# Residual chain of four layers: first layer with 512-column products and halved first weights, low-rank factors B on 64 rows, spills ahead of stores

**Profiler page.** One profiled execution on the slowest core, in us unless ns is written; L12 is line 12 of the kernel. 1 busy time (PEld: TensorE's weight loads), 2 busy tenths in 40 slices (PEclk: granted clock), 3 DMA queues, 4 the chain that ended last, 5 costly groups with the idle time before them and its releaser, 6 DMA issues.

```text
span 735.4 us, 12175 instructions
## 1 busy us (share of the span) xinstructions
PE 726.4 (99%) x4811; PEld 668.9 (91%) x4811; DVE 533.6 (73%) x594; ACT 433.5 (59%) x541; POOL 100.9 (14%) x193
## 2 busy tenths in 40 slices
PE   7999999999999999999999999999999999999998
PEld 6999998888999999888899999888889999988886
DVE  5798789957898997993747969582289799748022
ACT  5596766545598986545326948433358799643210
POOL 4000011131021101140530200000001112001010
PEclk9999999999999999999999999999999999999999
DMA  8997788598589879689999996735547898764542
GB/s 296 385 393 248 273 282 345 168 354 308 168 275 378 284 248 356 252 306 405 359 388 401 296 350 203 266 105 205 201 134 254 311 322 276 260 224 168 188 138 107
DMA packets 61548, 200.12 MB, mean 272 GB/s; under 512 B 7779, under 2 KB 15203, under 8 KB 61491
## 3 DMA queue, kind: packets, MB, share of 16 engines
q1 hardware_dynamic: 43666, 134.50, 51.9%
q0 software_dynamic: 17248, 64.32, 23.9%
q10 hardware_dynamic: 576, 0.52, 0.2%
HBM read 156.84 MB, written 42.47 MB: 271 GB/s over the span
## 4 chain that ended last, share of the span: by engine, by line
PE 94%; DMA 3%; SPq 1%; DVE 1%; issue 0%; ACT 0%
PE bank L1204 30%; PE bank L1205 29%; PE bank L1206 29%; PE bank L1273 4%; DMA w_lo_f<-w_dram 2%; PE bank L1280 2%; DVE w_lo L863 0%; SPq L366 0%; SPq L331 0%; ACT w_hi L585 0%; SPq L422 0%; DMA ids_sb<-ids_dram 0%; DVE lora_b L1014 0%; DVE val L1002 0%; DVE val L925 0%
## 5 line engine op out<-in xcount | busy, mean ns | idle before, releaser
L1204 PE MATMUL bank<-act,w_hi 128*128 128x256 f32 (+1 forms) x1472 | 466.0, 317 | 3.9 <-DVE w_lo L863 3.5
L1205 PE MATMUL bank<-act,w_hi 128*128 128x256 f32 (+1 forms) x1472 | 465.4, 316 | 0.0
L1206 PE MATMUL bank<-act,w_lo 128*128 128x256 f32 (+1 forms) x1472 | 464.7, 316 | 0.0
L1204 PEld LDWEIGHTS bank<-act,w_hi 128*128 128x128 f32 x1472 | 281.5, 191 | 21.6 <-DVE w_lo L863 3.9
L1206 PEld LDWEIGHTS bank<-act,w_lo 128*128 128x128 f32 x1472 | 281.5, 191 | 17.9
L1205 PEld LDWEIGHTS bank<-act,w_hi 128*128 128x128 f32 x1472 | 281.7, 191 | 15.8
L863 DVE TENSOR_TENSOR w_lo<-w_lo_f,w_hi 128x1024 fp32r<-128x1024 f32 x147 | 179.2, 1221 | 54.3 <-ACT w_hi L585 54.2
L585 ACT ACTIVATE w_hi<-w_lo_f 128x1024 fp32r<-128x1024 f32 (+1 forms) x151 | 155.7, 1033 | 67.7 <-PE bank L1206 27.0
L582 ACT ACTIVATE val<-bank,bias 128x512 f32<-128x512 f32 x96 | 64.1, 681 | 90.0 <-PE bank L1206 89.9
L910 DVE SCALAR_TENSOR_TENSOR w_lo_f<-w_lo_f,coeff_sb,aux 128x1024 f32<-128x1024 f32 x64 | 82.0, 1281 | 29.5 <-ACT w_lo_f L614 27.4
L585 ACT ACTIVATE act<-val 128x512 fp32r<-128x512 f32 (+1 forms) x120 | 71.2, 599 | 54.3 <-DVE val L1002 25.4
(11 more groups left out here) (46 smaller groups left out, 315.7 us busy)
## 6 DMA issues: line engine op xcount, KB each, us to landing
w_lo_f<-w_dram SPq DMA_DIRECT2D x91, 512.0 KB, 6.6
w_lo_f<-mask_dram SPq DMA_DIRECT2D x64, 512.0 KB, 4.5
kept_hi<-w_hi POOLq DMA_DIRECT2D x28, 512.0 KB, 6.8
kept_lo<-w_lo POOLq DMA_DIRECT2D x28, 512.0 KB, 8.5
aux<-w_dram POOLq DMA_DIRECT2D x32, 448.0 KB, 5.0
w_lo<-kept_lo SPq DMA_DIRECT2D x28, 512.0 KB, 3.6
w_hi<-kept_hi SPq DMA_DIRECT2D x28, 512.0 KB, 4.5
lora_b_f<-lb_dram SPq DMA_DIRECT2D x16, 512.0 KB, 6.3
```

The costliest lines, as they stand in the source:

```text
L1204: nc.tensor.matmul(dst, lhs_hi, moving_hi, start=start, stop=False, skip_group_check=more)
L1205: nc.tensor.matmul(dst, lhs_hi, moving_lo, start=False, stop=False, skip_group_check=more)
L1206: return nc.tensor.matmul(dst, lhs_lo, moving_hi, start=False, stop=stop, skip_group_check=more)
```

**Old kernel.**

| | before |
|---|---|
| median of 3 runs | 739.8 us (736.95 to 740.59) |
| profiled execution | 737.22 us |
| its span | 735.4 us |
| TensorE busy | 726.4 us (99%) |
| VectorE busy | 533.6 us (73%) |
| ScalarE busy | 433.5 us (59%) |
| GpSimd busy | 100.9 us (14%) |
| HBM read, written | 156.84 MB, 42.47 MB |
| B factors, loads | 16 of 512 KB |
| TensorE waits: for w_lo (L863), warm-up operand, first w_lo parts | 3.5, 2.0, 0.4 us |

**Reference program.**

```python
x = x + einsum('bsi,boi->bso', x, W0[ids0])                    # own weights per batch
x = x + (einsum('bti,oi->bto', x, W1) + b1
         + 2.0 * einsum('btr,bro->bto', einsum('bti,bir->btr', x, A1[ids1]), B1[ids1]))
x = x + (einsum('bsi,oi->bso', x, W2) + b2
         + coeff[:, None, None] * einsum('bsi,bio->bso', x, 2 * mask - 1))   # own mask per batch
x = x + (einsum('bsd,od->bso', x, W3) + b3
         + einsum('bsr,bor->bso', einsum('bsd,brd->bsr', x, A3[ids3]), B3[ids3]))
return x          # x: 8 x 256 x 1024, all float32; rank 16
```

**Change tried.** In the first layer the high and the low part of one batch's activations lie side by side, so that one matmul with the high weights streams both (512 columns, into a bank of its own for each batch), and a second adds the product of the low weights with the high part (256 columns) into the first half of that bank. A tile thus takes a pair of banks, four tiles are in flight instead of eight, and it is drained in two additions (`drain`, `drain_low`). The first two units are loaded and split in halves (before, the first in quarters and the second whole), and the second batch's x is loaded in pairs of tiles once the first half of the second unit is there. The factors B of both layers are loaded together as 64 rows (rank by batch), split in one copy and one subtraction for each layer, written to memory in eight copies each, and loaded back as the 128-row stack for both layers. In the fourth layer of the first group the spills come before the stores of the second and third quarter of the result, and the reloads after both.

```diff
+LORA_B_AT = {3: 8, 1: 9}
+COPIES = 4
+IN_PARTS = 2
...
+        bank_pairs = [ctx.enter_context(nc.psum_tensor(f"bank_pair{i}", [P, 2 * N], F32)) for i in range(4)]
+        banks = [bank_pairs[i // 2][:, i % 2 * N:(i % 2 + 1) * N] for i in range(8)]
-        kept_b = nc.dram_tensor("kept_b", [P, QUAD * D], F32, kind="Internal").ap()
+        kept_b = [nc.dram_tensor(f"kept_b{n}", [2, COPIES, RANK, QUAD * D], F32, kind="Internal").ap()
+                  for n in range(2)]
...
+        def both_parts(s, k, b):
+            return act[s][:, k * 2 * N + b * 2 * TOKENS:k * 2 * N + (b + 1) * 2 * TOKENS]
+        def factors(ap, layer, at):
+            n = 2 * at + (0 if layer == 3 else 1)
+            return ap[0:QUAD * RANK, n * D:(n + 1) * D]
+        def half_unit(ap, c):
+            return ap[:, c * UNIT // 2:(c + 1) * UNIT // 2]
+        def own_pair(t, h):
+            return bank_pairs[t % 4][:, :].rearrange("p (b h n) -> p b h n", b=PAIR, h=2)[:, :, h, :]
...
-            for c in range(FIRST_PARTS):
-                sp.dma_start(first_part(raw_slot(0), c), first_part(first_unit, c)).then_inc(
-                    part_loaded[c] if c < FIRST_PARTS - 1 else raw_loaded[0], 16)
-
-            for i in range(1, len(FIRST_UNITS) // PAIR):
-                load_unit(i, pick(w0, first_row * OT + FIRST_UNITS[i][0]))
+            for u in range(len(FIRST_UNITS) // PAIR):
+                src = pick(w0, first_row * OT + FIRST_UNITS[u][0])
+                if u < IN_PARTS:
+                    sp.dma_start(half_unit(raw_slot(u), 0), half_unit(src, 0)).then_inc(part_loaded[u], 16)
+                    sp.dma_start(half_unit(raw_slot(u), 1), half_unit(src, 1)).then_inc(raw_loaded[u], 16)
+                else:
+                    load_unit(u, src)
...
+            def keep_lora_b(g):
+                for n, layer in enumerate((3, 1)):
+                    pool.wait_ge(lora_b_lo, 2 * g + n + 1)
+                    for h in range(2):
+                        for c in range(COPIES):
+                            pool.dma_start(kept_b[layer // 2][h, c, :, :].rearrange("r (b d) -> (r b) d", b=QUAD),
+                                           factors(lora_b, layer, 1 - h).bitcast(F32)).then_inc(lora_b_kept, 16)
...
-            pool.wait_ge(part_loaded[FIRST_PARTS // 2 - 1], 16)
-            for k in range(KT):
-                pool.dma_start(first_tile(k, 1), x[KT + k, :, TOKENS:N]).then_inc(first_loaded[1][k], 16)
+            pool.wait_ge(part_loaded[1], 16)
+            for k in range(0, KT, 2):
+                pool.dma_start(val_tiles(k, 1)[:, :, TOKENS:N],
+                               x[KT + k:KT + k + 2, :, TOKENS:N].rearrange("k p n -> p k n")).then_inc(
+                    first_loaded[1][k], 16)
...
-            after = {AT["S1", 0]: (1, 1), AT["S4", 1]: (2, 2), AT["A22", 1]: (1, 2)}
             for i in range(PRODUCTS):
                 spill(3, i)
-                if i in after:
+                if i == AT["S1", 0]:
                     for n in range(HT):
-                        store(0, after[i], n)
...
+            for c in FINISHED[1:3]:
+                for n in range(HT):
+                    store(0, c, n)
+            for c in FINISHED[1:3]:
+                for n in range(HT):
+                    reload(0, c, n)
...
             # VectorE
-                tt(val_tile(o, j), own_bank(0, t)[:, :], val_tile(o, j), ALU.add).then_inc(own_drained, 1)
+                tt(by_batch(val_tile(o, j)), own_pair(t, 0), by_batch(val_tile(o, j)), ALU.add).then_inc(half_drained, 1)
+
+            def drain_low(g, t):
+                j, o = 1 - t // OT, t % OT
+                dve.wait_ge(half_drained, TILES * g + t + 1)
+                tt(by_batch(val_tile(o, j)), own_pair(t, 1), by_batch(val_tile(o, j)), ALU.add).then_inc(own_drained, 1)
...
             # TensorE
+            def two(dst, u, col, moving, moving_hi, start, stop):
+                lhs_hi = hi_slot(u)[:, col * P:(col + 1) * P]
+                lhs_lo = lo_slot(u)[:, col * P:(col + 1) * P]
+                nc.tensor.matmul(dst, lhs_hi, moving, start=start, stop=False)
+                return nc.tensor.matmul(dst[:, 0:TOKENS], lhs_lo, moving_hi, start=False, stop=stop)
...
-                        last = three(own_bank(layer, t)[:, b * TOKENS:(b + 1) * TOKENS], u,
-                                     (k - o) % KT if layer == 2 else k,
-                                     part(s, k % HT, 0)[:, b, :], part(s, k % HT, 1)[:, b, :],
-                                     n == 0, n == KT - 1)
+                        if layer == 0:
+                            last = two(banks[2 * (t % 4) + b], u, k, both_parts(s, k % HT, b),
+                                       part(s, k % HT, 0)[:, b, :], n == 0, n == KT - 1)
...
-        "lb1": np.tile(np.asarray(L1_cond_lora_Bs), (1, P // RANK, 1)),
+        "lb1": np.asarray(L1_cond_lora_Bs),
```

More of the change, by code:

```diff
@@ L224, in build @@
         first_split = sem("first_split")
-        part_loaded = [sem(f"part_loaded{c}") for c in range(FIRST_PARTS - 1)]
+        part_loaded = [sem(f"part_loaded{u}") for u in range(IN_PARTS)]
         part_hi = sem("part_hi")
@@ L319, in bank_sets, with own_bank @@
             return (banks[0:4], banks[4:8]) if layer == 1 else (banks[4:8], banks[0:4])
-        def own_bank(layer, t):
-            return banks[(t + (4 if layer == 2 else 0)) % 8]
+        def own_bank(t):
+            return banks[(t + 4) % 8]
+        def own_pair(t, h):
+            return bank_pairs[t % 4][:, :].rearrange("p (b h n) -> p b h n", b=PAIR, h=2)[:, :, h, :]
         @block.sync
@@ L355, in load_lora_a, with load_lora_b, reload_lora_b @@
                         lora_loaded, 16)
-            def load_lora_b(g, layer, table):
-                rows = rows_of(g, 1 + layer // 2, table.shape[0])
-                if layer == 1:
[L361 to L372, removed]
+            def load_lora_b(g):
+                if g:
+                    sp.wait_ge(lora_added, 4 * HT * 2 * g)
+                for layer, table in ((3, lb3), (1, lb1)):
+                    rows = rows_of(g, 1 + layer // 2, table.shape[0])
+                    for b in range(QUAD):
+                        sp.dma_start(factors(lora_b_raw, layer, 0)[b:QUAD * RANK:QUAD, :],
+                                     pick(table, rows[b])).then_inc(lora_b_loaded, 16)
+            def reload_lora_b(g, layer, b):
+                if layer == 1:
+                    sp.wait_ge(lora_b_kept, 2 * 2 * COPIES * 16 * (g + 1))
+                else:
+                    sp.wait_ge(lora_added, 4 * HT * (2 * g + 1))
+                sp.dma_start(lora_b[:, b * D:(b + 1) * D].bitcast(F32), kept_b[layer // 2].rearrange(
+                    "h c r n -> (h c r) n")[:, b * D:(b + 1) * D]).then_inc(lora_b_ready, 16)
             def load_own(g, i, rows):
@@ L443, in _ @@
                         load_shared_hi(g, 1, i - (RAW - HI))
+                    if i == RAW - 2:
+                        for b in range(QUAD):
+                            reload_lora_b(g, 1, b)
                 for i in range(OWN):
@@ L546, in _ @@
             pool.dma_start(kept_diag, aux_slot(0)).then_inc(diag_kept, 16)
-            for b in range(QUAD):
-                keep_lora_b(0, b)
+            keep_lora_b(0)
             for i in range(PRODUCTS):
@@ L571, in _ @@
                 reload(0, (2, 1), n)
-            for b in range(QUAD):
-                keep_lora_b(1, b)
+            keep_lora_b(1)
             masked_weights(1, 0)
@@ L684, in lora_a_part, with lora_b_part @@
                      lora_a_raw[:, :].rearrange("p (k r) -> p k r", r=RANK)).then_inc(lora_a_hi, 1)
[L686 to L694, removed]
+            def lora_b_part(g, layer):
+                act_e.wait_ge(lora_b_loaded, 2 * QUAD * 16 * (g + 1))
+                copy(factors(lora_b, layer, 1), factors(lora_b_raw, layer, 0), LORA_SCALE[layer]).then_inc(lora_b_hi, 1)
             def product_hi(g, layer, j):
@@ L718, in own_layer @@
                             merged_weight(g, i)
-                        if i == 2 * t + HI - 1 and t:
-                            if layer == 2:
-                                masked_drain(g, t - 1)
+                        if i == 2 * t + HI - 1 and t and layer == 2:
+                            masked_drain(g, t - 1)
                             result_hi(g, layer, t - 1)
@@ L724, in own_layer @@
                             sign(g, i + AHEAD)
+                    if layer == 0 and t:
+                        result_hi(g, layer, t - 1)
                     if layer == 0 and g == 0:
@@ L733, in own_layer @@
                     if layer == 0:
-                        for l, first in zip((3, 1), LORA_B_FROM):
-                            if first <= t < first + QUAD:
-                                lora_b_part(g, l, t - first)
+                        for l in (3, 1):
+                            if t == LORA_B_AT[l]:
+                                lora_b_part(g, l)
                 if layer == 2:
```

(74 more changed lines are left out.)

59 lines of the change are left out of this document (19 added, 40 removed).

**After the run.** Change in run time: -0.37%.

The changed kernel takes 736.35 us (median of 9 runs, 733.02 to 737.3), the kernel before 738.52 us in the same session (736.13 to 740.59): ratio 0.9963, 95% interval 0.9945 to 0.9981. It is faster by 0.4%, 2.2 us, where 730 us and a gain of 9.7 us were forecast. Two later sessions gave the changed kernel 735.88 and 735.59 us against 738.7 and 737.38 us. The first nine executions fall in two sets, three at 733.0 to 733.4 us and six at 736.2 to 737.3 us.

The account below looks back on a forecast made before the run. The prediction took TensorE, busy for 99% of the span, to bound the kernel: 739.8 - 9.2 (products) - 1.5 (start) + 1.0 (losses) = 730.1, so 730 us, with 723.5 to 735 as the range.

Parts of the forecast that it names:

- The fused product: First layer, both groups: a triple of products falls from 357.9 to 339.9 ns; 512 triples gain 9.2 us, all on the path.
- VectorE keeps pace: First layer: with doubled drains and fewer B steps, VectorE needs 4.5 us per tile against 5.4 us of TensorE.
- The start: Kernel start: halved units and later second-batch loads bring the second unit earlier, the first product waits longer; 1.5 us gain.
- The order of the stores: Spills in front of the stores free ring slots earlier; the wait there was only 0.4 us, so nearly no gain.
- the 1 us allowed for losses: About 1 us lost where x is split as well or loads are late, with DMA engines full at 380:400.
- The strongest way to the other side: First layer, both groups: VectorE becomes the pace, the clock falls again at new holes, 745 us; chance of slower 0.05.

**Why the gain was 2 us and not 10.**

**The fused product saves about a third of what was counted: this is the main cause.** The forecast took 119.3 ns for a 256-column product and 220.6 ns for a 512-column one, summed them for the new pair, and expected 18 ns for each of 512 triples, 9.2 us. This term is the step that failed. Measured start to start, three 256-column products take 360 ns and the pair mostly 353.3 ns (six pairs in 2.12 us): 6.7 ns, 3.4 us in all. With three products put back and all else as changed, the stretch with the second group's first layer grew from 177.96 to 179.63 us (1.67 us on 256 triples) and the kernel from 735.88 to 740.56 us.

Two things were wrong in the term. The 220.6 ns came from counting 68 products in a cut of 15 us; their busy times of 0.39 us overlap, so the count held products that only reach into the cut. Start to start it is 227 ns (and 120 ns for 256 columns, not 119.3), which makes the sum 347 ns and the saving 13 ns. And the pair mostly takes 353 ns and not this 347: a 512-column product between 256-column ones takes 232 to 241 ns there. Why is open. It is no fixed price of a pair: in one of the three profiled executions of the changed kernel nearly all pairs of the first group run at 347 ns, exactly the sum of the two kinds, and in the other two they run at 353 ns; the second group is at 353 ns in all three. With the order 512, 512, 256, 256 the same two triples take 697 ns in place of 707, and the kernel 733.56 us, but two pairs of 347 ns are 694 ns, so this does not show that the change of sizes is what costs.

Fusing can only save what a product takes beyond its columns, and that is small. With weights of 32 columns 64 products of 256 columns take 7.27 us, 113.6 ns each, and 227 ns for 512 columns is the same 113.5 ns for each 256; a 256-column product with 128 columns of weights takes 120 ns, some 6.4 ns more. The Trainium skill (TensorE: Matmul & The Clock Gate, LDWEIGHTS (loading the stationary operand)) says that the time of a weights load scales with the columns loaded. The trace agrees: a load is busy for 108 ns with 32 columns and for 190 ns with 128.

**VectorE keeps pace, as forecast, but in the first group only thanks to the smaller B steps.** The forecast had VectorE stay under TensorE's pace in the first layer, with 32 more drains of 0.69 us and 12 fewer steps of 1.22 us. The drains came to 43.8 us in place of 22.1 and the steps to 4.8 in place of 19.6, as counted. In the changed kernel's traces TensorE has no hole in the first layer behind the first four units, with VectorE busy for 18.96 of 20 us at 40 to 60 us. With the old path of the factors put back, VectorE has no idle time from 46 to 66 us, TensorE has a hole of 3.5 us and one of 0.9 us there, and the kernel takes 742.27 us, more than the 738.46 us of the kernel before: without the smaller B steps the rest of the change makes the kernel slower. In the second group the first layer took the same 177.96 us even so.

**A hole that the forecast did not have: the head of the second layer.** The forecast looked for late loads at 380 to 400 us and for VectorE's pace within the first layer, and put 1 us on the two together. What it missed is that the B factors of the second layer, formerly used where they were split, are now reloaded: 2 MB at about 101 us, in SyncE's queue just ahead of the unit that VectorE must sum next, while spills and weights already fill the DMA engines (share 1.02, 400 GB/s at 115 to 128 us). Before, that unit landed 9.7 us after its issue; in the changed kernel 15.6 us, and 16.7 us in a slower execution. VectorE works in order, its low part of the rank-16 product comes late, and TensorE stands: 0.2 us in the execution of 733.04 us, 2.6 us in that of 737.37 us (2.9 us of VectorE's wait ahead of it), and 1.6 us more as the granted clock falls to 0.79 over 126 to 134 us. With the reload issued one unit later the unit landed after 7.2 us and the hole was gone; the kernel took 734.36 us beside 735.59 us, a difference that the intervals do not resolve. The Trainium skill (DMA: Bandwidth & Descriptors, Issuing engines are not separate DMA queues) says that transfers of all issuing engines run on the same 16 DMA engines and interleave; the trace agrees: in 0.15 us at 103.2 us, packets of the queue of reloads and weights took 72.9% of the engines and packets of the queue of spills 26.5%. These holes fit a median that lies nearer to the kernel before than the execution of 733.04 us does, but one of 2 us and more stood in one of three profiles of the changed kernel alone, and how often it falls is not settled. Part of the missing slack may be the second drain itself: before, VectorE had the low part ready 1.1 us before TensorE needed it, and with the later reload only some 0.4 us; no run tested this.

**The start brought 0.4 us at best where 1.5 were counted.** The second unit comes in time as forecast, but the first product starts 1.1 us later, the fall of the clock stays (0.52 at 9 to 12.5 us), and the hole moved to the fourth unit, behind x of the second batch, which is loaded later than before. It was 1.5 to 3.9 us in nine profiles with the new beginning. With the old beginning put back the ratio to the kernel before was 0.9968 against 0.9966: not resolved.

**The order of the stores is worth nothing measurable, as forecast:** 735.98 us with the old order, 735.59 us with the new.

Of the 6.2 us between forecast and result, 5.8 us are the products and 1.1 us the start. The forecast also began from 739.8 us, a median of three, where nine executions gave 738.52 us, which is 1.3 us the other way; what is left, 0.7 us beyond the 1 us allowed for losses, is less than the holes that come and go. The strongest way to the other side, VectorE as the pace with 745 us, did not come in the changed kernel; the run with the old factor steps shows it in part (742.27 us, in the first group only).

**What to carry to other kernels.**

Read the cost of a matmul from start to start in the timeline, not from a count in a short cut, and for the very neighbours that it will have: fusing two products over the same columns saves only the few nanoseconds on top of the columns (here 7 to 13 ns of 360). When data that were used in place are sent through memory, look at what stands behind the reload in its queue and which in-order engine waits for that; one place later in the queue removed the late landing here, and in its one profile the hole behind it. Before moving a load earlier, see whether what it waits for has landed, since all loads behind it wait as well.

**What the hardware showed that was not expected.**

- A 256-column product took 120 ns among its kind, 113.6 ns with 32 columns of weights, and 112 to 120 ns next to a 512-column one; a 512-column product took 227 ns in the shared layers, 233 ns in a row of two in the first layer, and 230 to 241 ns between 256-column ones. What makes these last differences was not isolated.
- The same stream of alternating pairs ran at 347 ns a pair in one execution and at 353 ns in another, with the granted clock at 1.00 in both. The pace held from the last stall at the start to the end of the layer; what sets it was not isolated.
- A hole of 2.6 us at the second layer's head was followed by a fall of the granted clock that cost another 1.6 us; in the execution with a hole of 0.2 us there the clock stayed at 1.00.
- With a reload moved ahead, so that SyncE waited 6.2 us for the copies of the factors, the kernel was some 11 us slower, with holes of 3.7 us in the first group and 4.3 us in the second.
